# Turns in pairs, one addition earlier, low rows last: four reorderings in a perceiver kernel

### Which function is being tuned?

```python
x = x + gelu(ln(x) @ ctx^T) * (ln(x) @ ctx^T) @ ctx          # cross layer, 8192 context rows per batch
xn = ln(x, norm_w, norm_b)
q, k, v = xn @ Wq, xn @ Wkv[:, :64], xn @ Wkv[:, 64:]         # 8 heads of 64, one k and v for all
x = x + ln(softmax(q k^T / 8) v @ Wo, out_norm_w, out_norm_b) # self-attention
xn = ln(x); router on xn: top 2 of 8 experts, softmax gates
x = x + sum_e weight_e * (silu(xn @ gate_e^T) * (xn @ up_e^T)) @ down_e^T
```

### What does the change do?

Four reorderings; no arithmetic is added or removed. At even v TensorE turns two units' probabilities in a row (those five and four units back) and at odd v none. The row turns (second batch, and router) follow right behind, ahead of the unit's scores and values. VectorE adds the first cross result before it splits the values, and each further one a unit earlier. In the first expert block the gate product runs all high by high first, then the low weights, then the low rows, so that its start waits for the high parts only.

```diff
+            def cross_add(t):
+                xt = x_res[:, TB + t, :]
+                V.tensor_tensor(xt, ACC[t][:, :], xt, ALU.add).then_inc(cross_added, 1)
+
             k_lo(0)
             q_lo(0, 0)
+            dve.wait_ge(cross_done, B * NC)
+            cross_add(ADD_ORDER[0])
             v_lo(0)
 
             def b_behind(u):
-                t = tile_at(u, ADD_AT, 1)
-                if t is not None:
-                    if t == 0:
-                        dve.wait_ge(cross_done, B * NC)
-                    xt = x_res[:, TB + ADD_ORDER[t], :]
-                    V.tensor_tensor(xt, ACC[ADD_ORDER[t]][:, :], xt, ALU.add).then_inc(cross_added, 1)
+                t = tile_at(u + 1, ADD_AT, 1)
+                if t is not None and t >= 1:
+                    cross_add(ADD_ORDER[t])
...
             for v in range(PIPE):
-                if 0 <= v - TURN_LAG < ALL:
-                    w = v - TURN_LAG
+                for w in (v - TURN_LAG, v - TURN_LAG + 1):
+                    if v % 2 == 1 or not 0 <= w < ALL:
+                        continue
                     pe.wait_ge(prob_done, w + 1)
                     if w >= 2:
                         pe.wait_ge(probT_lo_done, w - 1)
                     turn(TURN[w % 2], prob[:, w % SLOTS, :]).then_inc(prob_turned, 1)
+                t = tile_of(v, B_TURN_AT)
+                if t is not None:
...
+                    xn_turn("b", TB + t, B_TURN, own=False)
+                t = tile_of(v, Z_TURN_AT)
+                if t is not None:
...
+                    z_turn(t, Z_TURN, own=False)
                 if v < ALL:
                     b, h, i = v // UNITS, v % UNITS // TB, v % TB
...
-                t = tile_of(v, B_TURN_AT)
-                if t is not None:
...
-                    xn_turn("b", TB + t, B_TURN, own=False)
-                t = tile_of(v, Z_TURN_AT)
-                if t is not None:
...
-                    z_turn(t, Z_TURN, own=False)
...
             def gu(s, half):
-                pe.wait_ge(split_lo_done, number_of(s, 2 * half + 1) + 1)
+                if (s, half) == (0, 0):
+                    pe.wait_ge(split_hi_done, 2)
+                    pe.wait_ge(xg_hi_done, 1)
+                    for j in range(KD):
+                        nc.tensor.matmul(GATE[0][:, :], xg_hi[0][:, tile_cols(j)], gu_hi[0][:, j, :], start=j == 0, stop=False)
+                    pe.wait_ge(split_lo_done, 2)
+                    for j in range(KD):
+                        nc.tensor.matmul(GATE[0][:, :], xg_hi[0][:, tile_cols(j)], gu_lo[0][:, j, :], start=False, stop=False)
+                    pe.wait_ge(xg_lo_done, 1)
+                    for j in range(KD):
+                        nc.tensor.matmul(GATE[0][:, :], xg_lo[0][:, tile_cols(j)], gu_hi[0][:, j, :], start=False, stop=j == KD - 1)
+                    x_turn(1)
+                else:
+                    pe.wait_ge(split_lo_done, number_of(s, 2 * half + 1) + 1)
...
                 for m, bank_of in ((0, GATE), (1, UP)):
-                    if (s, half, m) == (0, 0, 1):
-                        x_turn(1)
+                    if (s, half, m) == (0, 0, 0):
+                        continue
...
             for s in range(STEPS):
-                pe.wait_ge(xg_lo_done, s + 1)
+                if s >= 1:
+                    pe.wait_ge(xg_lo_done, s + 1)
```

More of the change, by code:

```diff
@@ L1535, in _ @@
                     turn(TURN[w % 2], prob[:, w % SLOTS, :]).then_inc(prob_turned, 1)
+                t = tile_of(v, B_TURN_AT)
+                if t is not None:
+                    if t < 2:
+                        pe.wait_ge(proj_lo_done, split_to(2 + t))
+                    elif t == 2:
+                        pe.wait_ge(xT_lo_done["b"], TB + 2)
+                    else:
+                        pe.wait_ge(oT_lo_done, 1)
+                    xn_turn("b", TB + t, B_TURN, own=False)
+                t = tile_of(v, Z_TURN_AT)
+                if t is not None:
+                    if t == 0:
+                        pe.wait_ge(y_scaled, 3)
+                    elif t == 1:
+                        pe.wait_ge(oT_lo_done, 6)
+                    else:
+                        pe.wait_ge(xT_lo_done["c"], 2 * t - 3)
+                    z_turn(t, Z_TURN, own=False)
                 if v < ALL:
```

### What does the profiler show before the change?

The page is one execution under the profiler, slowest core; times in us unless marked ns, Lnnn a source line. Parts: engine busy times, 40 slices in busy tenths (PEclk is TensorE's granted clock), DMA queues, the critical chain, the costliest instruction groups (busy, mean ns, idle before and its releaser), DMA issues.

```text
span 1336.5 us, 18207 instructions
## 1 busy us (share of the span) xinstructions
PE 1308.2 (98%) x6085; PEld 1078.6 (81%) x6085; DVE 863.0 (65%) x1165; ACT 684.1 (51%) x951; POOL 405.2 (30%) x343
## 2 busy tenths in 40 slices
PE   8999999999999999999999899999999999999997
PEld 6888888888888888888887677787888888888886
DVE  6644444444485444444445776867999999999994
ACT  3333333333344333333334775744887787787783
POOL 2222222222254222222222763637322222211211
PEclk9999999999999999999999999999999999999999
DMA  7232222222222222222220002033445831466300
GB/s 279 76 125 96 94 94 94 94 94 94 95 95 95 94 94 94 94 99 102 104 72 0 1 1 95 12 132 118 143 133 194 308 111 32 150 213 218 92 9 1
DMA packets 51066, 138.40 MB, mean 104 GB/s; under 512 B 5440, under 2 KB 5952, under 8 KB 51008
## 3 DMA queue, kind: packets, MB, share of 16 engines
q1 hardware_dynamic: 45776, 127.17, 26.7%
q0 software_dynamic: 5232, 10.50, 3.9%
HBM read 223.63 MB, written 10.22 MB: 175 GB/s over the span
## 4 chain that ended last, share of the span: by engine, by line
PE 92%; DVE 4%; ACT 2%; issue 1%; DMA 0%; POOL 0%; POOLq 0%; SPq 0%; ACTq 0%
PE bank L1367 29%; PE bank L1369 28%; PE bank L1368 28%; PE bank L1375 4%; PE bank L1397 1%; DVE probT_lo L1159 1%; DVE activated L1151 1%; PE bank L1546 1%; PE bank L1547 1%; ACT probT_hi L801 0%; ACT prob L807 0%; DVE q_o L1099 0%; DMA x_res<-in_x 0%; DVE gu_lo L1081 0%; PE bank L1525 0%
## 5 line engine op out<-in xcount | busy, mean ns | idle before, releaser
L480 POOL TENSOR_TENSOR ctxN_lo<-ctxN_raw,ctxN_hi 128x512 fp32r<-128x512 f32 x128 | 165.3, 1291 | 501.6 <-DVE ctxN_hi L980 501.6
L986 DVE TENSOR_TENSOR hid<-bank,activated 128x512 f32<-128x512 f32 x128 | 88.4, 691 | 275.1 <-ACT activated L691 275.1
L691 ACT ACTIVATE activated<-bank 128x512 f32<-128x512 f32 x128 | 76.6, 598 | 359.1 <-PE bank L1369 357.5
L1367 PE MATMUL bank<-ctxN_hi,hidT_lo 128*128 128x512 f32 x512 | 199.4, 389 | 0.1
L1369 PE MATMUL bank<-ctxN_hi,hidT_hi 128*128 128x512 f32 x512 | 199.2, 389 | 0.0
L1368 PE MATMUL bank<-ctxN_lo,hidT_hi 128*128 128x512 f32 x512 | 199.2, 389 | 0.0
L1367 PE MATMUL bank<-xT_hi,ctxT_lo 128*128 128x512 f32 x508 | 198.1, 390 | 0.0
L1369 PE MATMUL bank<-xT_hi,ctxT_hi 128*128 128x512 f32 x508 | 197.7, 389 | 0.0
L1368 PE MATMUL bank<-xT_lo,ctxT_hi 128*128 128x512 f32 x508 | 197.6, 389 | 0.0
L1081 DVE TENSOR_TENSOR gu_lo<-raw,gu_hi 128x2048 fp32r<-128x2048 f32 x69 | 156.4, 2293 | 10.0 <-ACT gu_hi L754 5.9
L1367 PE MATMUL bank<-gu_hi,xT_lo 128*128 128x512 f32 x376 | 149.0, 396 | 1.3 <-DVE gu_lo L1081 0.5
(11 more groups left out here) (253 smaller groups left out, 2413.9 us busy)
## 6 DMA issues: line engine op xcount, KB each, us to landing
raw<-in_gate_up SPq DMA_DIRECT2D x69, 1024.0 KB
ctxT_raw<-in_ctx_turned SPq DMA_DIRECT2D x64, 512.0 KB, 3.7
ctxN_raw<-in_ctx_rows SPq DMA_DIRECT2D x64, 512.0 KB, 4.5
wo_raw<-in_gate_up SPq DMA_DIRECT2D x23, 1024.0 KB
xn<-in_down SPq DMA_DIRECT2D x23, 1024.0 KB
x_res<-in_down SPq DMA_DIRECT2D x23, 1024.0 KB
out_x<-x_res SPq DMA_DIRECT2D x8, 256.0 KB, 2.5
xn_rows<-xn SPq DMA_DIRECT2D x8, 256.0 KB, 2.5
```

Of the source, the lines that this page charges most:

```text
L480: nc.gpsimd.tensor_tensor(ctxN_lo[:, k % 2, :], ctxN_raw[:, (k // 2) % 2, k % 2, :], f32(ctxN_hi[:, k % 2, :]), ALU.subtract).then_inc(ctx ...
L691: nc.scalar.activation(activated[:, k % 2, :], X1[k % 2][:, :], ACT.Gelu_apprx_tanh).then_inc(gelu_done, 1)
L986: V.tensor_tensor(hid[:, k % 2, :], X1[k % 2][:, :], activated[:, k % 2, :], ALU.mult).then_inc(hid_done, 1)
L1367: nc.tensor.matmul(out_ap, l_lo, r_hi, start=start and i == 0, stop=False)
```

### How fast was the old version?

| | before |
|---|---|
| time, median of 3 | 1339.16 us (1338.66 to 1340.95) |
| the profiled execution's own time | 1338.36 us |
| its span | 1336.5 us |
| TensorE (PE) busy | 1308.2 us, 98% |
| VectorE (DVE) busy | 863.0 us, 65% |
| ScalarE (ACT) busy | 684.1 us, 51% |
| GpSimd (POOL) busy | 405.2 us, 30% |
| chain that ended last | PE 92%, DVE 4%, ACT 2% |
| idle time before the first matmuls of the experts' products (376 of them) | 1.3 us in all |
| waits of TensorE for the probabilities' low parts | 6.3 us, 8 waits |

### What was predicted before the run?

TensorE was taken to set the pace, so only shortening its stream or its few waits counts. Terms of -0.3 - 1.2 - 0.4 + 1.2 = -0.7 us were read as no change: 1338.5 us, range 1335.6 to 1340.8.

### What happened to the run time?

Change in run time: +0.97%.

The changed kernel takes 1352.07 us (median of 6 runs, 1350.29 to 1353.37) against 1338.91 us before (6 runs): a ratio of 1.0097, with a 95% interval of 1.0084 to 1.0110. It is 13.2 us slower where no change was forecast.

The account below looks back on a forecast made before the run.

Parts of the forecast that it names:

- nothing from the pairing itself: Self-attention: two turns in a row cost TensorE 0.87 us against 0.88 for two single turns; 32 x 0.01 = 0.3 us, within rounding.
- something that earlier turns might shorten: Self-attention: the upside, TensorE's 6.3 us of waits for the probabilities' low parts, if earlier turns shorten some.
- Row turns in front: Second batch's row turns ahead of scores and values: 1.2 us of ready products stand behind GpSimd waits, lost once.
- The strongest slower way: Each of four second-batch row turns stalls with 1.2 us of ready work behind it, nothing taken up later: 4.8 us lost, 1342 us.
- Cross addition and low rows: Earlier cross addition gains 1.2 us at the self-attention block's head; low rows last in the first expert block gain 0.4 us.

### Why was the prediction wrong?

**The main cause.** The prediction was 1338.5 us with a range of 1335.6 to 1340.8; the time is 1352.07. The kernel is slower because the pairs turn every even unit one unit earlier, while the buffer that receives its high part (room for two heads) is given back only at step v = 4h+5 of the loop (a head h is the four units 4h to 4h+3), by the last values products of head h-2. The turn of unit 4h+2, which now comes right behind them and goes into the same bank as unit 4h, waits until ScalarE and VectorE have made the high and the low part of unit 4h: 1.13 us, ten times, 11.3 us. With room for three heads and everything else of the order kept (the room comes from leaving out the low parts of two other operands, with as many matmuls), the kernel takes 1340.13 us, a ratio of 1.0008 in place of 1.0097, and nearly all of the gain behind unit 13 lies at the steps of these waits (9.9 of 10.4 us). With single turns that are all four units back, the wait is there without pairs (eleven times 1.56 us, 1356.74 us).

**The step that failed: "nothing from the pairing itself".** The prediction priced a pair by TensorE's own stream, 0.79 us for two turns. That figure held; a pair after the change that finds everything ready (start, duration) shows it again, 779.65 to 780.44:

```profile
779.65 1.03 PE L1378 MATMUL bank<-ident,prob 128*128 128x128 f32 x8
...
780.44 0.48 PE L1568 MATMUL bank<-kT_lo,q_o 128*128 128x512 f32 x1
```

What it left out was where the early unit's result goes. Pairing is also a change of lag, from five units to four for half the units, and what set the limit was the buffer behind the turn: with the four slots for probabilities and the two turn banks unchanged, a third place in it took most of the loss away. The list of TensorE's waits before named only low parts, 6.3 us, and the prediction took them as something that earlier turns might shorten. They grew to 19.9 us. The trace before held the sign on another engine, among the waits of ScalarE (total us, times, longest; L1369 is the last matmul of a values product there):

```profile
ACT probT_hi L801 <- PE bank L1369: 16.0, 10, 3.4
```

Ten high parts already waited for the buffer then. With turns five units back they were still done in time: none of TensorE's eight waits for low parts stood at v = 4h+7, where unit 4h+2 was turned. With single turns five units back and all else of the change kept, the kernel takes 1342.75 us, so pairs and their lag cost 9.3 us.

The Trainium skill says, in Perfetto Trace Analysis, Optimization Strategy, that the same gap coming back over a stretch on the engine that should be full can mean too little SBUF or PSUM for the next tile. The trace agrees: the gap is 1.13 us, at every fourth unit with few exceptions, and with a third place in SBUF 2.0 of the ten gaps' 11.3 us are left.

**Row turns in front: mis-sized.** (These turns of the second batch's rows, and of the rows for the router, were moved ahead of the unit's scores and values.) The forecast was a loss of 1.2 us, once, as later waits take up the earlier delays. Measured, with single turns: 1342.75 us with the row turns in front and 1337.53 us with them behind, 5.2 us. These are their waits, first with the row turns behind, then in front (start, duration; in brackets the idle time before the row and what ended it):

```profile
748.13 0.63 PE L1378 MATMUL bank<-ident,xn 128*128 128x128 f32 x4 [1.73 <-POOL xn L536]
753.12 0.63 PE L1378 MATMUL bank<-ident,xn 128*128 128x128 f32 x4 [1.17 <-POOL xn L536]
759.55 0.66 PE L1378 MATMUL bank<-ident,xn 128*128 128x128 f32 x4 [0.86 <-DVE xT_lo L945]
```

```profile
748.10 0.63 PE L1378 MATMUL bank<-ident,xn 128*128 128x128 f32 x4 [2.90 <-POOL xn L536]
760.90 0.66 PE L1378 MATMUL bank<-ident,xn 128*128 128x128 f32 x4 [2.01 <-DVE xT_lo L945]
864.71 0.63 PE L1378 MATMUL bank<-ident,x_res 128*128 128x128 f32 x4 [0.95 <-POOL x_res L542]
```

The two waits for GpSimd's xn went much as forecast: the first grew by 1.17 us, and the second was taken up. The forecast left out the rest: the third row turn waits 1.15 us longer, for the low part of the second batch's rows; at v = 62 a wait of 0.95 us for GpSimd's x_res is new; and the wait of 2.90 us was followed by a slow clock, an estimated 1.7 us (below). In these two traces the scores of unit 20 start 762.91 - 760.40 = 2.51 us later, those of unit 63 4.50 us. The 5.2 us are no fixed price: in the changed kernel with room for three heads, row turns in front and pairs together cost about 3 us by the ratios (1.0008, against 0.9985 with neither). The strongest slower way that the prediction named, four row turns that stall with nothing taken up, 4.8 us, comes near the 5.2 us by luck: only two of the four stalled, and it is not the main cause.

**Cross addition and low rows: the sum right, its parts not shown.** The forecast was a gain of 1.2 + 0.4 us. With these two parts alone the kernel takes 1337.53 us against 1339.18 us, a ratio of 0.9985 (0.9974 to 0.9997). The 1.0 us wait of the scores for the cross addition is gone, but the query product behind it, which should have lost most of its wait of 0.53 us, still waits 0.40. In the two profiled executions the scores of unit 8 come 2.26 us earlier (734.20 to 731.94), the experts' first product 1.15 us (917.64 to 916.49) and the end 1.3 us. So the gain at the head was larger than forecast, part of it was lost again ahead of the experts, and a gain from the low rows isn't shown. In the whole change the scores of unit 9 still start 1.41 us earlier than before (736.01 to 734.60), those of unit 11 1.50 us later (742.47 to 743.97), behind longer waits for low parts and a slow clock.

### What carries over to other kernels?

When a step is moved earlier in a software pipeline, follow its result through every buffer up to the last reader, and look at which unit that reader gives the buffer back: a lag of five units may be exactly what the buffer allows. A repeated wait of one fixed length, at one phase of the loop, is the sign of it; the engine in the middle tells what it stood idle for. And a step that waits for another engine goes behind the work that is ready, not in front of it.

### What did the runs show of the hardware that was not expected?

In self-attention three of these kernels show stretches of about 3.4 us at a lower clock, each behind pauses of TensorE: the changed kernel one, that with single turns and row turns in front one, that with pairs at odd v three; the kernel before shows none. In the kernel with single turns and row turns in front, busy time and clock by stretch (us, PE, PEld, DVE, ACT, POOL busy, granted clock, DMA):

```profile
745.00:748.40 3.40, 0.50 (x5) 0.33 (x4) 2.90 (x7) 3.03 (x7) 2.26 (x2) 1.00 0.00 0
748.40:752.40 4.00, 4.00 (x15) 3.27 (x14) 1.61 (x4) 1.51 (x4) 3.97 (x4) 0.57 0.00 0
752.40:757.00 4.60, 4.60 (x30) 3.90 (x30) 3.01 (x7) 2.29 (x7) 3.62 (x4) 1.00 0.01 4
```

TensorE was busy for 0.50 of 3.40 us, and then worked at a granted clock of 0.57, most of the stretch at 1.2 instead of 2.4 GHz; its products started 0.43 us apart (749.09 to 749.52) instead of 0.23. At full clock those 4.0 us would be about 4.0 x 0.57 = 2.3 us, so I estimate that it cost 1.7 us. The changed kernel has such a stretch as well:

```profile
734.00:738.40 4.40, 2.23 (x15) 1.54 (x14) 4.28 (x10) 3.42 (x8) 3.10 (x4) 1.00 0.01 2
738.40:742.40 4.00, 4.00 (x14) 3.21 (x13) 2.73 (x7) 3.33 (x7) 2.08 (x3) 0.58 0.00 0
```

From the scores of unit 8 to those of unit 13 it takes 13.07 us, and the kernel with room for three heads, in the same order and with a clock of 1.00 there, 11.48 us: 1.6 us that belong to this stretch of the profiled execution. TensorE had been busy for 2.23 of the 4.40 us before it, and for just as long in the same piece of work of the kernel that kept its clock (734.60 to 739.00 us there), so the busy time of that stretch alone doesn't settle whether the clock falls; what does was not tried.
